# Four layers on eight cores: the small-head attentions make all keys in their head, and the value matmuls stand behind the next pair of scores

## The chip, the cores and the metric

The kernel runs on the 8 cores of one Trainium2 chip. Each core computes one of eight sequences, with no exchange between cores. The time is that of the slowest core, in microseconds, as the median of several executions.

## The reference

Per core, x is 256 x 128 and the context is 1601 x 64. Four layers follow one another, each a cross attention on the context and a feed-forward part, each behind a layer norm:

```python
    x = x + _L0_xattn_ref(_layernorm(x), ctx_512, ...)   # 16 heads of 8
    x = x + _L0_ffn_ref(_layernorm(x), ...)              # attention over heads, 8 experts
    x = x + _L1_xattn_ref(_layernorm(x), ctx_512, ...)   # 16 heads of 64
    x = x + _L1_ffn_ref(_layernorm(x), ...)              # quantised linears, convolution
    x = x + _L2_xattn_ref(_layernorm(x), ctx_512, ...)   # 1 head of 128
    x = x + _L2_ffn_ref(_layernorm(x), ...)              # 8 routed experts
    x = x + _L3_xattn_ref(_layernorm(x), ctx_512, ...)   # 16 heads of 8
    x = x + _L3_ffn_ref(_layernorm(x), ...)              # 32 routed experts
```

An attention is `softmax(q k^T * scale) v`, in float32. In layers 0 and 3 the heads have 8 columns (`small_attention`, stages a0 and a3). In layer 1 the projections are folded into query and output (`folded_attention`, stage a1, the context attention), so that keys and values are the context itself.

## The kernel before

Eight stages run one after another: a0, f0, a1, f1, a2, f2, a3, f3. Each is a block in which the five engines have their own instruction lists; a barrier stands between blocks. In every attention one list of steps with due times (`Plan`, `timed`) is sorted once; each engine runs its share of it in that order, and waits on counters for what it needs. The unit of due time is one tile of 128 keys; there are KT = 13.

**The small-head attention.** Sixteen heads make G = 4 groups of HG = 4; a group's queries lie in 32 rows per head as fp16 parts (high, low, high, and one row for the negated row maximum). The 256 queries make QT = 2 blocks of 128. So there are 8 units u, group u // 2 and block u % 2, each with these steps:

- M, 13 matmuls (four heads by three pieces of 512 keys and one for the rest) for scores with queries in rows, whose maxima VectorE takes (L673); they run one unit ahead. MF collects and negates the maxima, Q2 turns them on TensorE (L489) and ScalarE copies four single rows into the queries (L588).
- S, 7 chunks of two key tiles: scores with keys in rows (L421), into one of SB = 2 slots `ps_s`; ScalarE takes the exponential (L559) into one of PB = 4 buffers.
- PV, the value matmuls of a chunk (L441, fp32), all into `ps_o`; A copies the result (L595). T, W and O, for the last group's two units, normalise, project and add to x.

K projects the keys of a group, in two halves of 801 and 800 columns (L389, L390). It borrows a slot of the scores. ScalarE copies the half as fp16 (L541), and KD on VectorE puts the low parts in (L644, `scalar_tensor_tensor` from the slot). The slot is free only then, and the next scores wait for that. V makes the values the same way. Q1 projects a group's queries (L483), ScalarE writes them in two forms (L579, L581), and QD on GpSimd adds these in four dependent steps of 32 rows (L724), after which M may start. K and Q1 of group 0 run in the head, ahead of unit 0; those of groups 1 to 3 are spread over the units before they are needed.

E splits the weights of the expert layer two stages on into fp16 parts, in 16 jobs of 256 KB or so through three buffers: ScalarE rounds every other one of the 12 weight jobs (`ExpertSplit.round`, L207), GpSimd does the rest (L223, L226, L229) and frees the buffer for the next load, which SyncE issues.

**The context attention** has 8 units (two heads, all queries) with the same kinds of steps: two matmuls per tile of scores (L1122, L1123), values (L1135), maxima (L1146, L1261), and GpSimd adds the exponentials up (L1307, L1311).

**Layer norms.** VectorE takes the moments, ScalarE the root of the variance, VectorE the reciprocal. ScalarE's functions come in tables; a change of table is a load of its own in the trace (ACT_TABLE_LOAD). The exponentials have another table than the root.

In the due times the value matmuls of chunks k and k + 1 come half a step behind the scores of chunk k + 2:

```python
            for k in range(NCH):
                timed += [(base + 2 * k - 2, dict(kind="S", chunk=k, queries=q2, **f)),
                          (base + 2 * min(k | 1, NCH - 1) + 0.5 + 0.01 * (k % 2), dict(kind="PV", chunk=k, **f))]
```

Of the kernel before, what the change touches and what calls it, by code (L numbers as in the profile page):

```python
# [12 lines left out]
F16 = mybir.dt.float16  # L13
# [103 lines left out]

def layer_norm(nc, g, name, ahead):
# [50 lines left out]
class ExpertSplit:  # L169

# [27 lines left out]
    def by_scalar(self, job):  # L198

        return job % 2 == 0 and len(self.jobs[job][3]) == 2  # L200
# [8 lines left out]
    def rest(self, pool, job):  # L209
# [9 lines left out]
        if self.by_scalar(job):  # L219

            pool.wait_ge(self.rounded, job // 2 + 1)
# [10 lines left out]
def small_attention(nc, g, name, w, ahead, scale, experts, first=None):  # L232
# [13 lines left out]
    with ExitStack() as c:  # L246
# [9 lines left out]
        k16, v = sb("k16", [P, G, LK], F16), sb("v", [P, KT, H * HV])  # L256
        stats, xn = sb("stats", [P, NT, 6]), sb("xn", [P, NT, D])
        qf, qneg, q16 = sb("qf", [P, S]), sb("qneg", [P, S], F16), sb("q16", [P, G, HG, S], F16)
# [12 lines left out]
        kj, k_high, kc, vj, vf = sem("k_made"), sem("k_high"), sem("k_split"), sem("v_made"), sem("v_out")  # L271
# [19 lines left out]
        timed = []  # L291
        for h in range(2):
            timed += [(head - 1 + 0.1 * h, dict(kind="K", g=0, half=h)), (head - 0.5 + 2 * h, dict(kind="KD", g=0, half=h))]
        for k in range(len(SIXES)):
            timed.append((head + 1.2 + 2 * k, dict(kind="V", six=k)))
        for n in range(1, G):
            for h in range(2):
                when = -3.1 + 4 * h if n == 1 else 2 * KT * (n - 1) - 8 + 6 * h
                timed += [(when, dict(kind="K", g=n, half=h)), (when + 2.5, dict(kind="KD", g=n, half=h))]
        for u in range(G * QT):  # L300
# [5 lines left out]
            if f["q"] == 0:  # L306
                timed += [(window - 6, dict(kind="Q1", g=f["g"])), (window - 5.9, dict(kind="QD", g=f["g"]))]
# [3 lines left out]
            for k in range(NCH):  # L311
                timed += [(base + 2 * k - 2, dict(kind="S", chunk=k, queries=q2, **f)),
                          (base + 2 * min(k | 1, NCH - 1) + 0.5 + 0.01 * (k % 2), dict(kind="PV", chunk=k, **f))]
            timed.append((base + KT - 0.4, dict(kind="A", **f)))
            if f["g"] == G - 1:
                timed += [(base + KT + 1.6, dict(kind="T", **f)), (base + KT + 4.6, dict(kind="W", **f)), (base + KT + 6.6, dict(kind="O", **f))]
        timed.append((4, dict(kind="B")))
        timed += [(KT * (0.5 + 7 * k / len(split.jobs)), dict(kind="E", job=k)) for k in range(len(split.jobs))]
        incs = {"S": dict(qk=1, ex=1), "PV": dict(pv=1), "M": dict(mm=1, mr=1), "MF": dict(nm=1), "K": {}, "KD": {}, "V": {},
# [5 lines left out]
        turns = [op for op in plan.steps if op["kind"] in ("S", "K", "V")]  # L325
# [49 lines left out]
        def _(pe):  # L375
# [34 lines left out]
            def emit(op):  # L410
# [33 lines left out]
                elif k == "M":  # L444
                    if op["first"]:

                        pe.wait_ge(qb, op["g"] + 1)
                    if op["q"] == 0 and op["j"] == 0 and op["piece"] < 2:

                        pe.wait_ge(kc, 2 * op["g"] + op["piece"] + 1)  # L450
# [56 lines left out]
        def _(act):  # L507
# [29 lines left out]
            def keys_out(op):  # L537
# [3 lines left out]
                nc.scalar.activation(k16[:, op["g"], c0:c0 + n], op["slot"][:, 0:n], ACT.Copy).then_inc(k_high, 1)  # L541
# [8 lines left out]
            def emit(op):  # L550
# [22 lines left out]
                elif k == "Q1":  # L573

                    act.wait_ge(mj, at(op, "mj"))
                    if op["g"]:

                        act.wait_ge(qb, op["g"])
                    nc.scalar.activation(qneg[:, :], op["bank"][:, 0:S], ACT.Identity, bias=bqn[:, op["g"]:op["g"] + 1],  # L579
                                         scale=g.cols[:, 9:10]).then_inc(qx, 1)  # L580
# [1891 lines left out]
```

## Time and profile before

| | us |
|---|---|
| median of 3 executions | 633.47 |
| lowest and highest | 633.02, 634.0 |
| the profiled execution | 634.94 |
| its span on the slowest core, core 4 | 633.1 |
| spans of the eight cores | 627.1 to 633.1 |
| mean granted clock of TensorE, of full | 0.846 to 0.856 |

The span is the time from the first to the last instruction on a core. Times in views are from its start. TensorE's clock has two levels, 1.2 and 2.4 GHz; the views give the granted share, 0.50 or 1.00, as a mean over a stretch. PE is TensorE's matmuls, PEld its weight loads, DVE VectorE, ACT ScalarE, POOL GpSimd and SP SyncE. Matmuls are pipelined and their ends are modelled, so the distance between two starts says more than a duration.

### The profile page before, as it was taken

To read this page: it belongs to the slowest core of one execution; us is meant where nothing else is said; L and a number is where in the kernel's file an instruction comes from. 1 tells how busy PE (TensorE), PEld (TensorE's weight loads), DVE (VectorE), ACT (ScalarE), POOL (GpSimd) and SP (SyncE) were. 2 spreads that over 40 slices of the span, in tenths; PEclk is the share of its full clock that TensorE was granted. 3 is DMA by queue.
4 is the path that set the end of the run, shared out by engine and by line. 5 is a ranking of instruction groups with operands and counts; after the bars stand their busy time and mean duration, and the time that the engine had idled before them with its cause. 6 is when DMAs were issued, how large, how long until landed. Compare 5 with 4: busy or idle time off the path is not lost. (4 is left out here: it accounts for less than half of the span.)

```text
span 633.1 us, 10362 instructions; the slowest of 8 cores (627.1 to 633.1 us)
## 1 busy us (share of the span) xinstructions
PE 481.1 (76%) x3866; PEld 241.2 (38%) x3866; DVE 356.0 (56%) x735; ACT 307.7 (49%) x520; POOL 277.2 (44%) x216
## 2 busy tenths in 40 slices
PE   1798989945744899999999733485945889899586
PEld 0333334422621345455445322133623334344254
DVE  4867667513935855655563046224645777684174
ACT  4367667741335244434444303333651777677553
POOL 3127558202700088777778900030541376591024
PEclk9979899985556999999999955565976899899799
DMA  7202110022001000000000000001010011110000
GB/s 170 77 2 58 28 51 23 6 59 47 0 0 34 1 2 1 1 1 1 1 1 2 1 11 0 1 1 57 2 54 0 3 55 39 52 39 22 1 1 9
DMA packets 10623, 14.42 MB, mean 23 GB/s; under 512 B 3451, under 2 KB 5506, under 8 KB 10446
## 3 DMA queue, kind: packets, MB, share of 16 engines
q1 hardware_dynamic: 10254, 12.94, 7.6%
q10 hardware_dynamic: 320, 0.82, 0.7%
q8 instruction: 31, 0.51, 0.3%
q14 instruction: 18, 0.15, 0.1%
HBM read 13.62 MB, written 0.13 MB: 22 GB/s over the span
## 5 line engine op out<-in xcount | busy, mean ns | idle before, releaser
L673 DVE TENSOR_REDUCE a_mx<-a_ps_m 128x1 f32<-128x512 f32 x192 | 127.0, 689 | 54.3 <-PE a_ps_m L455 53.4
L559 ACT ACTIVATE a_prob<-a_ps_s 128x1024 f32<-128x1024 f32 (+1 forms) x112 | 105.6, 961 | 47.5 <-PE a_ps_s L421 46.3
L1261 DVE TENSOR_REDUCE a_mx<-a_ps_m 128x1 f32<-128x400 f32 (+1 forms) x128 | 69.8, 571 | 41.4 <-PE a_ps_m L1146 40.1
L1209 ACT ACTIVATE a_prob<-a_ps_s 128x1024 f32<-128x1024 f32 (+1 forms) x56 | 53.5, 961 | 71.5 <-PE a_ps_s L1123 71.3
L455 PE MATMUL a_ps_m<-a_k,a_q 128*128 128x512 f16 (+1 forms) x256 | 78.7, 358 | 8.7 <-POOLq L727 5.4
L1311 POOL TENSOR_TENSOR a_sum_w<-a_sum_w,a_prob 128x1024 f32<-128x1024 f32 x32 | 75.2, 2350 | 12.5 <-ACT a_prob L1209 9.3
L421 PE MATMUL a_ps_s<-a_q,a_k 128*128 128x512 f16 (+1 forms) x208 | 66.3, 397 | 14.2 <-DVE a_k L644 13.9
L441 PE MATMUL a_ps_o<-a_prob,a_v 128*9 128x128 f32 (+1 forms) x1664 | 67.2, 279 | 0.7 <-ACT a_prob L559 0.7
L724 POOL TENSOR_TENSOR a_q<-a_qf,a_qneg 32x256 f16<-32x256 f32 x32 | 21.4, 669 | 77.9 <-ACT a_qf L581 61.4
L1135 PE MATMUL a_ps_o<-a_prob,ctx_v 128*64 128x256 f32 (+1 forms) x416 | 52.0, 387 | 0.0
L441 PEld LDWEIGHTS a_ps_o<-a_prob,a_v 128*9 128x9 f32 (+1 forms) x1664 | 35.1, 91 | 40.9 <-issue 32.5
L1307 POOL TENSOR_TENSOR a_sum_w<-a_prob 128x1024 f32<-128x1024 f32 x8 | 18.9, 2357 | 64.1 <-ACT a_prob L1209 64.1
L226 POOL TENSOR_SCALAR a_raw_w<-a_raw_w 128x512 f32<-128x512 f32 (+1 forms) x24 | 36.7, 1529 | 20.7 <-ACT f_w L207 19.1
L1146 PE MATMUL a_ps_m<-ctx_a,a_q_a 128*128 128x400 f16 (+1 forms) x128 | 41.3, 345 | 3.3 <-DVE a_mx L1261 1.6
L1123 PE MATMUL a_ps_s<-a_q_b,ctx_b 65*128 65x512 f16 (+1 forms) x104 | 39.5, 380 | 0.0
L1122 PE MATMUL a_ps_s<-a_q_a,ctx_a 128*128 128x512 f16 (+1 forms) x104 | 39.5, 379 | 0.0
L455 PEld LDWEIGHTS a_ps_m<-a_k,a_q 128*128 128x128 f16 x256 | 21.9, 100 | 44.6 <-issue 19.9
L1135 PEld LDWEIGHTS a_ps_o<-a_prob,ctx_v 128*64 128x64 f32 (+1 forms) x416 | 27.0, 136 | 22.6 <-issue 11.1
L2154 POOL TENSOR_TENSOR f_h<-f_h 128x256 f16<-128x256 f32 x33 | 22.1, 670 | 28.6 <-ACT f_h L2140 27.9
L421 PEld LDWEIGHTS a_ps_s<-a_q,a_k 128*128 128x128 f16 (+1 forms) x208 | 17.9, 102 | 33.3 <-DVE a_k L644 18.0
L229 POOL TENSOR_TENSOR f_w<-a_raw_w,f_w 128x512 f16<-128x512 f32 (+1 forms) x24 | 28.5, 1187 | 2.0
L1563 POOL TENSOR_TENSOR f_prod<-f_qkv 128x1152 f32<-128x1152 f32 x2 | 7.0, 3504 | 39.9 <-DVE f_qkv L1594 39.9
(365 smaller groups left out, 778.3 us busy)
## 6 DMA issues: line engine op xcount, KB each, us to landing
a_raw_w<-in_f_wg SPq DMA_DIRECT2D x7, 256.0 KB, 5.5
a_raw_w<-in_f_wu SPq DMA_DIRECT2D x7, 256.0 KB, 3.6
a_raw_w<-in_f_wd SPq DMA_DIRECT2D x7, 256.0 KB, 3.0
weights<-in_a_wk_a SPq DMA_DIRECT2D x2, 256.0 KB, 7.0
weights<-in_a_wq SPq DMA_DIRECT2D x2, 256.0 KB, 8.6
weights<-in_f_we SPq DMA_DIRECT2D x1, 512.0 KB
weights<-in_a_wq SPq DMA_DIRECT2D x1, 512.0 KB, 4.8
weights<-in_a_wo SPq DMA_DIRECT2D x1, 512.0 KB, 7.6
```

Source lines behind the costliest of these rows:

```text
L421: r = nc.tensor.matmul(slot[0:n, i * N:(i + 1) * N], k16[:, op["g"], t * P:t * P + n], q16[:, op["g"], :, op["q"] * P:(op["q"] + 1) * P], ...
L441: r = nc.tensor.matmul(ps_o[W * j:W * j + HV, 0:P], v[0:n, t, h0:h0 + HV], prob[0:n, m % PB, i * N + j * P:i * N + (j + 1) * P], start=t = ...
L455: r = nc.tensor.matmul(bank[:, i * n:(i + 1) * n], q16[:, op["g"], op["j"] + i, op["q"] * P:(op["q"] + 1) * P], k16[:, op["g"], k0:k0 + n] ...
L559: nc.scalar.activation(prob[0:n, m % PB, 0:width], op["slot"][0:n, 0:width], ACT.Exp).then_inc(ex, 1)
L673: nc.vector.reduce_max(mx[:, op["par"], op["j"], op["piece"]:op["piece"] + 1], bank[:, 0:n], AX.X).then_inc(mr, 1)
L1122: nc.tensor.matmul(slot[0:n, bank], g.ctx_a[:, t * P:t * P + n], q_a[:, op["par4"], :], start=True, stop=False)
L1123: r = nc.tensor.matmul(slot[0:n, bank], g.ctx_b[0:C1, t * P:t * P + n], q_b[:, op["par4"], :], start=False, stop=True)
L1135: r = nc.tensor.matmul(ps_o[DC * j:DC * j + DC, 0:S], g.ctx_v[0:n, t, :], prob[0:n, m % PB, i * N + j * S:i * N + (j + 1) * S], start=t == ...
L1146: nc.tensor.matmul(ps_m[(op["count"]["mm"] - 1) % MB][:, 0:n], q_a[:, op["par4"], q0:q0 + P], g.ctx_a[:, k0:k0 + n], start=True, stop=True ...
L1209: nc.scalar.activation(prob[0:n, m % PB, 0:width], ps_s[m % SB][0:n, 0:width], ACT.Exp).then_inc(ex, 1)
L1261: nc.vector.reduce_max(mx[:, op["q"], op["j"], op["piece"]:op["piece"] + 1], ps_m[(op["count"]["mm"] - 1) % MB][:, 0:n], AX.X).then_inc(mr, 1)
L1311: nc.gpsimd.tensor_tensor(dst, dst, prob[:, m % PB, :], ALU.add).then_inc(sp_, 1)
```

## The change

In the small-head attentions:

- All keys are projected in the head. Group 0 goes as before (its split on VectorE is now the step K0). For groups 1 to 3 ScalarE copies a half as float32 into `kf`, which frees the slot, and GpSimd splits it (KD: a scale into `kneg`, an add into `k16`).
- The queries of groups 1 to 3 are projected in the head too, in one step QA with three matmuls in one slot; ScalarE writes one form, GpSimd makes the other. Unit 0's first maxima wait for their own head's queries instead of all four.
- The value matmuls of a pair of chunks come two due units later, behind the next pair of scores; A, T, W and O follow. V, the split of its weights and E get new due times.
- ScalarE rounds all 12 weight jobs.

In the context attention the value matmuls come two due units later too, A 2.3 and N 1.0 later. At the end of ScalarE's list of every stage but the last, `root_ready` takes a root of one column into a tile that nobody reads.

```diff
+def root_ready(nc, g):
+    nc.scalar.activation(g.root[:, :], g.cols[:, 0:1], ACT.Sqrt)
...
     def by_scalar(self, job):
-        return job % 2 == 0 and len(self.jobs[job][3]) == 2
+        return len(self.jobs[job][3]) == 2
...
+        timed += [(head - 3, dict(kind="Q1", g=0)), (head - 2.9, dict(kind="QD", g=0))]
         for h in range(2):
-            timed += [(head - 1 + 0.1 * h, dict(kind="K", g=0, half=h)), (head - 0.5 + 2 * h, dict(kind="KD", g=0, half=h))]
-        for k in range(len(SIXES)):
-            timed.append((head + 1.2 + 2 * k, dict(kind="V", six=k)))
+            timed += [(head - 1 + 0.1 * h, dict(kind="K", g=0, half=h)), (head - 0.5 + 2 * h, dict(kind="K0", half=h))]
+        timed.append((head + 0.5, dict(kind="QA")))
         for n in range(1, G):
             for h in range(2):
-                when = -3.1 + 4 * h if n == 1 else 2 * KT * (n - 1) - 8 + 6 * h
-                timed += [(when, dict(kind="K", g=n, half=h)), (when + 2.5, dict(kind="KD", g=n, half=h))]
+                timed += [(head + 1.5 + 1.4 * (2 * (n - 1) + h), dict(kind="K", g=n, half=h)), (head + 1.6 + 1.4 * (2 * (n - 1) + h), dict(kind="KD", g=n, half=h))]
+            timed.append((head + 1.7 + 1.4 * (2 * (n - 1) + 1), dict(kind="QD", g=n)))
+        for k in range(len(SIXES)):
+            timed.append((head + 9.9 + 1.4 * k, dict(kind="V", six=k)))
...
-            if f["q"] == 0:
-                timed += [(window - 6, dict(kind="Q1", g=f["g"])), (window - 5.9, dict(kind="QD", g=f["g"]))]
...
-                          (base + 2 * min(k | 1, NCH - 1) + 0.5 + 0.01 * (k % 2), dict(kind="PV", chunk=k, **f))]
-            timed.append((base + KT - 0.4, dict(kind="A", **f)))
+                          (base + 2 * min(k | 1, NCH - 1) + 2.5 + 0.01 * (k % 2), dict(kind="PV", chunk=k, **f))]
+            timed.append((base + KT + 1.9, dict(kind="A", **f)))
...
-        timed += [(KT * (0.5 + 7 * k / len(split.jobs)), dict(kind="E", job=k)) for k in range(len(split.jobs))]
+        timed += [(KT * (1.8 + 5.8 * k / len(split.jobs)), dict(kind="E", job=k)) for k in range(len(split.jobs))]
...
             if prior and prior["kind"] == "S":
                 engine.wait_ge(ex, at(prior, "ex"))
+            elif prior and prior["kind"] == "K" and prior["g"] == 0:
+                engine.wait_ge(k_zero, prior["half"] + 1)
             elif prior and prior["kind"] == "K":
-                engine.wait_ge(kc, 2 * prior["g"] + prior["half"] + 1)
+                engine.wait_ge(k_out, 2 * prior["g"] + prior["half"] - 1)
+            elif prior and prior["kind"] == "QA":
+                engine.wait_ge(q_out, G - 1)
...
-                        pe.wait_ge(qb, op["g"] + 1)
+                        if op["u"]:
+                            pe.wait_ge(qb, op["g"] + 1)
+                    if op["u"] == 0 and op["piece"] == 0:
+                        pe.wait_ge(q_step, op["j"] + 1)
...
+                elif k == "QA":
+                    slot_free(pe, op)
+                    for n in range(1, G):
+                        r = nc.tensor.matmul(op["slot"][:, (n - 1) * S:n * S], wq[:, n, :], g.xnT[:, 0, :], start=True, stop=True)
+                    r.then_inc(qj, 1)
...
-                nc.scalar.activation(k16[:, op["g"], c0:c0 + n], op["slot"][:, 0:n], ACT.Copy).then_inc(k_high, 1)
+                if op["g"] == 0:
+                    nc.scalar.activation(k16[:, 0, c0:c0 + n], op["slot"][:, 0:n], ACT.Copy).then_inc(k_high, 1)
+                else:
+                    nc.scalar.activation(kf[:, 2 * op["g"] - 2 + op["half"], 0:n], op["slot"][:, 0:n], ACT.Copy).then_inc(k_out, 1)
...
+                elif k == "QA":
+                    act.wait_ge(qj, 1)
+                    for n in range(1, G):
+                        nc.scalar.activation(qf[:, n, :], op["slot"][:, (n - 1) * S:n * S], ACT.Identity, bias=bqs[:, n:n + 1],
+                                             scale=g.cols[:, 1:2]).then_inc(q_out, 1)
...
-            values_split()
...
+                elif k == "K0":
+                    if first:
                         keys_split(op)
+                    if op["half"] == 1:
+                        values_split()
...
+                        pool.wait_ge(q_out, op["g"])
+                        nc.gpsimd.tensor_scalar(qneg[:, :], qf[:, op["g"], :], g.cols[:, 3:4], None, ALU.mult).then_inc(qx, 1)
+                        pool.wait_ge(qx, op["g"] + 1)
...
+                elif k == "KD":
+                    i, n = 2 * op["g"] - 2 + op["half"], HALVES[op["half"]][1]
+                    pool.wait_ge(k_out, i + 1)
+                    if i:
+                        pool.wait_ge(kc, i)
+                    nc.gpsimd.tensor_scalar(kneg[:, 0:n], kf[:, i, 0:n], g.cols[:, 2:3], None, ALU.mult).then_inc(kn, 1)
+                    pool.wait_ge(kn, i + 1)
+                    c0 = HALVES[op["half"]][0]
+                    nc.gpsimd.tensor_tensor(k16[:, op["g"], c0:c0 + n], kf[:, i, 0:n], kneg[:, 0:n], ALU.add).then_inc(kc, 1)
...
-                timed += [(base + 2 * k - 2, dict(kind="S", chunk=k, queries=q2, **f)), (base + 2 * min(k | 1, NCH - 1) + 0.5 + 0.01 * (k % 2), dict(kind="PV", chunk=k, **f))]
-            timed += [(base + KT - 0.4, dict(kind="A", **f)), (base + KT + 3.2, dict(kind="N", **f)), (base + KT + 11.2, dict(kind="O", **f))]
+                timed += [(base + 2 * k - 2, dict(kind="S", chunk=k, queries=q2, **f)), (base + 2 * min(k | 1, NCH - 1) + 2.5 + 0.01 * (k % 2), dict(kind="PV", chunk=k, **f))]
+            timed += [(base + KT + 1.9, dict(kind="A", **f)), (base + KT + 4.2, dict(kind="N", **f)), (base + KT + 11.2, dict(kind="O", **f))]
```

## Rows read from the trace of the kernel before

**Rows 1.** ScalarE's timeline in the two small-head attentions: start, duration, what, idle before.
```profile
32.56 1.02 ACT L559 ACTIVATE a_prob<-a_ps_s 128x1024 f32<-128x1024 f32 x1 [0.44 <-PE a_ps_s L421]
...
121.89 1.09 ACT L588 ACTIVATE a_q<-a_ps_m 1x128 f16<-1x128 f32 x4
...
124.59 0.27 ACT L595 ACTIVATE a_acc<-a_ps_o 128x128 f32<-128x128 f32 x1
...
132.68 0.28 ACT L595 ACTIVATE a_acc<-a_ps_o 128x128 f32<-128x128 f32 x1 [0.53 <-PE a_ps_o L441]
...
493.72 1.02 ACT L559 ACTIVATE a_prob<-a_ps_s 128x1024 f32<-128x1024 f32 x1 [0.44 <-PE a_ps_s L421]
...
589.83 0.28 ACT L595 ACTIVATE a_acc<-a_ps_o 128x128 f32<-128x128 f32 x1 [0.53 <-PE a_ps_o L441]
```

**Rows 2.** Windows, first attention, four units with keys: length, busy per engine, clock, DMA.
```profile
62.82:76.90 14.08, 12.62 (x141) 5.30 (x142) 9.24 (x16) 9.19 (x16) 6.63 (x7) 0.88 0.05 19
...
sum 54.98, PE 49.45 PEld 20.87 DVE 38.45 ACT 38.17 POOL 34.95; mean PE 12.36 PEld 5.22 DVE 9.61 ACT 9.54 POOL 8.74
```

**Rows 3.** Windows, first attention, a unit without keys.
```profile
100.99:111.44 10.45, 10.28 (x138) 4.43 (x137) 8.62 (x15) 8.05 (x14) 9.57 (x8) 1.00 0.04 9
```

**Rows 4.** Waits of TensorE in the two loops: total, times, longest.
```profile
PE a_ps_s L421 <- DVE a_k L644: 6.7, 5, 1.7
...
PE a_ps_s L421 <- DVE a_k L644: 7.2, 6, 1.7
```

**Rows 5.** Timeline of the two heads, all engines.
```profile
13.08 1.19 PE L483 MATMUL a_ps_m<-xnT,weights 128*128 128x256 f32 x2 [5.87 <-ACT xnT L524]
...
17.72 1.04 DVE L644 SCALAR_TENSOR_TENSOR a_k<-a_k,cols,a_ps_s 128x801 f16<-128x801 f16 x1
...
31.46 1.06 PE L421 MATMUL a_ps_s<-a_q,a_k 128*128 128x512 f16 x2
...
470.89 0.61 PE L389 MATMUL a_ps_s<-ctx_a,a_wk_a 128*128 128x512 f16 x1 [6.14 <-DVE a_wk_b L628]
...
472.20 0.63 PE L389 MATMUL a_ps_s<-ctx_a,a_wk_a 128*128 128x512 f16 x1
```

**Rows 6.** Windows, context attention, one unit.
```profile
253.69:272.51 18.82, 18.41 (x115) 9.62 (x115) 10.91 (x24) 8.30 (x11) 14.29 (x8) 1.00 0.00 1
```

**Rows 7.** TensorE's timeline in a unit without keys.
```profile
106.15 0.62 PE L441 MATMUL a_ps_o<-a_prob,a_v 128*9 128x128 f32 x16
...
106.71 0.39 PE L455 MATMUL a_ps_m<-a_k,a_q 128*128 128x512 f16 x1
...
106.93 0.59 PE L421 MATMUL a_ps_s<-a_q,a_k 128*128 128x512 f16 x2
```

**Rows 8.** Groups of ScalarE, first loop: count, busy, mean ns, idle before.
```profile
L207 ACT ACTIVATE f_w<-a_raw_w 128x512 f16<-128x512 f32 x6 | 3.7, 624 | 0.0
```

**Rows 9.** Windows, second attention's head.
```profile
470.80:474.00 3.20, 3.11 (x10) 1.49 (x10) 0.65 (x2) 1.06 (x2) 0.00 (x0) 0.50 0.06 24
```

**Rows 10.** Groups of GpSimd, first loop.
```profile
L226 POOL TENSOR_SCALAR a_raw_w<-a_raw_w 128x512 f32<-128x512 f32 x12 | 17.9, 1489 | 10.5 <-ACT f_w L207 9.6 <-POOL a_q L724 0.4
L229 POOL TENSOR_TENSOR f_w<-a_raw_w,f_w 128x512 f16<-128x512 f32 x12 | 13.9, 1156 | 1.0
...
L724 POOL TENSOR_TENSOR a_q<-a_qf,a_qneg 32x256 f16<-32x256 f32 x12 | 8.0, 670 | 32.5 <-ACT a_qf L581 23.2 <-ACT a_qneg L579 8.6
```

**Rows 11.** The page, DMA issues: count, KB each, median us to landing.
```profile
a_raw_w<-in_f_wg SPq DMA_DIRECT2D x7, 256.0 KB, 5.5
```

**Rows 12.** Timeline of the end of the first attention and the next stage's start.
```profile
135.26 0.28 ACT L599 ACTIVATE a_onT<-a_ps_m 128x128 f32<-128x128 f32 x1 [2.30 <-PE a_ps_m L498]
...
136.13 0.29 DVE L703 TENSOR_TENSOR x_sb<-a_ps_m,x_sb 128x128 f32<-128x128 f32 x1 [1.36 <-PE a_ps_m L501]
...
137.31 1.28 ACT L1390 ACT_TABLE_LOAD   x1 [1.77 <-PEq L72]
...
137.75 0.30 DVE L1371 BATCH_NORM_AGGREGATE mv<-f0m_stats 128x2 f32<-128x6 f32 x2
```

More of the change, by code:

```diff
@@ L219, in rest @@
         if self.by_scalar(job):
-            pool.wait_ge(self.rounded, job // 2 + 1)
+            pool.wait_ge(self.rounded, job + 1)
         else:
@@ L324, in small_attention @@
         sides = {(op["kind"], op["u"]): op for op in plan.steps if op["kind"] == "Q2"}
-        turns = [op for op in plan.steps if op["kind"] in ("S", "K", "V")]
+        turns = [op for op in plan.steps if op["kind"] in ("S", "K", "V", "QA")]
         for i, op in enumerate(turns):
@@ L575, in emit @@
                     act.wait_ge(mj, at(op, "mj"))
[L576 to L580, printed above, removed]
-                    nc.scalar.activation(qf[:, :], op["bank"][:, 0:S], ACT.Identity, bias=bqs[:, op["g"]:op["g"] + 1],
-                                         scale=g.cols[:, 1:2]).then_inc(mf, 1)
+                    nc.scalar.activation(qneg[:, :], op["bank"][:, 0:S], ACT.Identity, bias=bqn[:, 0:1], scale=g.cols[:, 9:10]).then_inc(qx, 1)
+                    nc.scalar.activation(qf[:, 0, :], op["bank"][:, 0:S], ACT.Identity, bias=bqs[:, 0:1], scale=g.cols[:, 1:2]).then_inc(mf, 1)
+                elif k == "QA":
[3 more added lines that the diff above has]
+                                             scale=g.cols[:, 1:2]).then_inc(q_out, 1)
                 elif k == "Q2":
@@ L601, in _ @@
             plan.run(emit)
+            root_ready(nc, g)
         @block.vector
@@ L639, in keys_split @@
             def keys_split(op):
-                dve.wait_ge(k_high, 2 * op["g"] + op["half"] + 1)
+                dve.wait_ge(k_high, op["half"] + 1)
                 c0, n = HALVES[op["half"]]
-                part = k16[:, op["g"], c0:c0 + n]
-                nc.vector.scalar_tensor_tensor(part, part, g.cols[:, 2:3], [k["slot"] for k in turns if k["kind"] == "K" and (k["g"], k["half"]) == (op["g"], op["half"])][0][:, 0:n],
-                                               ALU.mult, ALU.add).then_inc(kc, 1)
+                part = k16[:, 0, c0:c0 + n]
+                nc.vector.scalar_tensor_tensor(part, part, g.cols[:, 2:3], turns[op["half"]]["slot"][:, 0:n], ALU.mult, ALU.add).then_inc(k_zero, 1)
             if not first:
@@ L673, in emit @@
                         nc.vector.reduce_max(mx[:, op["par"], op["j"], op["piece"]:op["piece"] + 1], bank[:, 0:n], AX.X).then_inc(mr, 1)
-                elif k == "KD":
-                    if first or op["g"]:
+                elif k == "K0":
+                    if first:
                         keys_split(op)
+                    if op["half"] == 1:
+                        values_split()
                 elif k == "MF":
@@ L944, in _ @@
             plan.run(emit)
+            root_ready(nc, g)
         @block.vector
@@ L2140, in _ @@
                     nc.scalar.activation(h1[:, m % HB, :], h[:, m % 2, :], ACT.Copy).then_inc(cast, 1)
+            if ahead:
+                root_ready(nc, g)
             act.wait_ge(down, NC + HB)
@@ L2316, in network @@
         g.rstdt = g.rstd[:, :].rearrange("p (b q) -> p q b", q=QT)
+        g.root = sb("root", [P, 1])
         g.rms, g.rrms = sb("rms", [P, NT]), sb("rrms", [P, NT])
```

31 lines of the change are left out of this document (22 added, 9 removed).

## Prediction

> **What bounds the kernel now.** I read the busy time by stretch first, then the waits of TensorE, then the timeline around both. The two small-head attentions run 8 units of work each (4 groups of heads by 2 blocks of queries). Their loop runs from the first exponential to the last accumulator copy: 32.56 to 132.96 us in the first, 493.72 to 590.11 in the second, so 100.4 and 96.4 us [rows 1]. The units inside are of two kinds, and the reader should see that in the windows. Four units in a row take 54.98 us, 13.2 to 14.1 each [rows 2]: in these the next group's keys are projected. A unit without keys takes 10.45 us from one copy of row maxima to the next (100.99 to 111.44) [rows 3]. In the last unit, which has no maxima to make for a successor, the copies are 8.1 us apart (124.59 to 132.68) [rows 1].
>
> The waits say why: TensorE's scores wait for VectorE's second half of the keys (the line that splits them, L644) for 6.7 and 7.2 us [rows 4]. The keys borrow one of the two score slots, and the slot is free only when ScalarE has copied them and VectorE, which takes its row maxima in order, has come round to the 1.04 us split [rows 5]. What the wait table shows is only part: the projection's own matmuls, the query projection and a granted clock of 0.88 in some of these units [rows 2] make up the rest. In the 10.45 us units the matmul row is busy for 10.28 us at a granted clock of 1.00, the level of 2.4 GHz [rows 3]; VectorE has 8.62 and ScalarE 8.05. I take this as what a unit costs once nothing stalls it.
>
> The context attention is another matter: a steady unit of it is 18.82 us, of which 18.41 are matmuls at clock 1.00 [rows 6].
>
> **The change, part by part.** *Keys and queries made in the head.* Out of the loop go, per attention, six key halves, three query projections, six VectorE splits and the slot waits. Then the loop is seven units at one pace, the last at 8.1, and some 0.5 us from a unit's first exponential into its cadence. At 10.45 that is 81.8 us. Two things move the pace. The value matmuls go behind the next pair of scores, so the first scores of a unit now come with hardly anything between them and the four one-row copies of the negated maxima (1.09 us on ScalarE, queued behind an exponential [rows 1]); before, two value chunks of 0.56 us each covered them [rows 7]. By the order of the queue I expect 0.6 us of that to show, and 0.4 us to come back, since the same value matmuls now cover the wait for the maxima themselves. Bounds: nothing, or the whole 1.1. ScalarE also gets six more roundings of expert weights per attention, 0.62 us each [rows 8]; spread over the units that is about 0.5 us in each, against the 2.4 us it has free [rows 3]. I take 10.6, hence 7 x 10.6 + 8.6 = 82.8 us, and the loops give 17.6 + 13.6 = 31.2 us.
>
> *What the heads pay.* A key half costs 1.31 us of TensorE where the granted clock is 0.50, 1.2 GHz (470.89 to 472.20) [rows 5, 9], half of that at the upper level. A query projection costs up to 1.19 us (13.08) [rows 5]. Six halves and three projections are therefore 11.4 us at the lower level, 5.7 at the upper, laid between the thirteen maxima matmuls of unit 0. Those are VectorE's: 12 reductions set that pace today, so part of the new matmuls is hidden. But the order is rigid. All three query projections stand between the first and the second maxima matmul, so VectorE idles for them; in the first attention the first new key half must also wait until VectorE has split the last old one, behind that second maximum. Against it, the first maxima no longer wait for the four GpSimd steps that build the queries but for one of them: three of 0.67 us less, 2.0 us [rows 10]. In the second attention the old keys are split long before; in the first they are not (the split starts at 17.72 [rows 5]), so it gets hardly any of this. Bounds: nothing, or all 11.4. I take 5 us for the first head (its first scores start at 31.46 now [rows 5]) and 1 for the second.
>
> *GpSimd* takes over the split of six halves, and its cover is time. A half is a scale and an add on 801 columns. From 1.49 and 1.16 us for 512 columns [rows 10] that is 2.33 + 1.81 = 4.1 us; two halves and a query group (a scale of half of 1.49, four steps of 0.67) come to 11.7, with the gaps between dependent steps 12.5 us. A group is needed every two units, 21.2 us, the first some 18 us after its first keys are copied (10 us of head, 8 of loop). So GpSimd isn't late. Next in its queue stand the expert weights, which start only behind the third group, 37 us after the first keys. The fourth expert load needs the first buffer back: 2.75 us more, and 5.5 us from issue to landing [rows 11], 45 us after the first keys, while ScalarE reaches that job about 42 us after them. ScalarE then stands about 3 us, TensorE less, since the order gives it some 4 us of work meanwhile that needs no new exponential. I charge 0.5 us per attention; bounds 0 and 3.
>
> *The square root's table.* Each stage's first act is a layer norm, whose ScalarE step loads a table for 1.28 us at 137.31, while VectorE has the moments at 138.05 [rows 12]. Loaded at the end of the stage before, it saves 138.59 - 138.05 = 0.5 us, not 1.28, in eight places: 4.0 us. It costs where ScalarE ends the stage. In the small attentions the last copy ends at 135.54 and VectorE at 136.42; a load and a one-column activation after the copy end near 137.0, so these two stages end 0.6 us later. Elsewhere VectorE, GpSimd or TensorE work on behind ScalarE and hide it. Net -2.8 us; bounds -4 and, if the load is made again in the next block, +1.5.
>
> The Trainium skill ("ScalarE: Activation LUTs", What ACT_TABLE_LOAD costs) speaks against this part: it puts a drain of 1380 ns behind the 1283 ns of a load, 2.66 us for a switch. By that, an estimate from its figures, the two late tails would each cost 1.4 us more, and the sum would stand at about 610.
>
> *The context attention.* Value matmuls are reordered, none removed. TensorE has 0.4 us per unit in which no matmul runs [rows 6], so eight units can give at most 3.3; a new wait could cost as much. I take 0.
>
> **The sum.** -31.2 + 6 + 1 - 2.8 = -27.0 us. The profiled execution took 634.94 us (633.1 of span, 1.8 around it), which gives 607.9; it was 1.5 us above the median of the runs, 633.47, so against that I forecast 606.5, said as **607 us**, with 600 to 614 for this case alone.
>
> **The rivals.**
> (a) *The heads give back more.* If the head's matmuls stay at 1.2 GHz and VectorE idles for all of them, each head pays the whole 11.4 us: 607 + 17 = 624, or about 616 if one does. For it: the second attention's head ran at 0.50 [rows 9]. Against it: that stretch had holes, and the new one has none.
> (b) *The pace isn't the floor.* Start to start, 512 columns take 0.22 us and a value chunk 0.56 [rows 7]: 25 x 0.22 + 6.5 x 0.56 + 0.3 = 9.4 us of a unit's 10.45. If the reordering takes out the holes between them, fourteen units gain 0.7 to 1.2 us each: 590 to 597. Against it: the holes sit at the change from one kind of matmul to the other, and there are as many as before. The Trainium skill ("Perfetto Trace Analysis", Identifying the Most-Contended Engine) is on this side: matmul occupancy is not a good measure of the distance to the limit. The 10.28 of 10.45 above is such an occupancy.
> (c) *The copies of the maxima show whole.* A wait of 1.1 us instead of a net 0.15 in fourteen units: 607 + 13 = 620. For it: nothing stands between any more. Against it: the maxima themselves are ready earlier.
> (d) *Slower: GpSimd becomes the bound.* Maxima and scores of the next group wait for its 12.5 us per group. It is hidden up to 21.2 us, 1.7 times my figure. To eat all 27 us over six groups it must take 25.7, 2.05 times; at three times it is 607 + 6 x 16.3 = 705. Against it: its operations keep their mean within the groups shown [rows 10], all beside a busy VectorE.
> (e) *The context attention is disturbed*: 0.4 to 0.5 us more in each of its 8 units, 611.
> The table loads being repeated, the part that could fail to do what it says, is 612.
>
> **How the numbers follow.** Forecast 0.62 (with the 611 and 612 cases in it); (a) 0.13; (b) 0.09; (c) 0.08; (d) 0.03; others, from several small waits, 0.05. To leave out no more than 2 in 10 the range reaches into (a) and (b) and over one bad head: **594 to 621 us**. 0.2% is about what a measurement of this kernel can tell from no change. Only (d) and half of the others reach 632: faster 0.95, same 0.02, slower 0.03.
>
> **What would show it.** The loops: copies of the accumulator 10.4 to 10.8 us apart in all units from the second, no wait of scores on a key split, granted clock 1.00 throughout. The heads: first exponential near 37.5 us in the first attention, and in the second about 1 us later from the stage's start than now; maxima starting one GpSimd step after the queries. GpSimd: key halves of 4.1 us, done some 37 us after they begin, no wait of maxima on it. Tables: no load ahead of a layer norm but the very first, moments to square root without a gap, and 0.6 us more at the end of the two small attentions. Wrong would be: units above 11 us with TensorE waiting for ScalarE's copies, a head more than 8 us longer, or ScalarE standing at an expert load for more than 4 us.

## The result, and the profile after

The changed kernel takes 619.14 us (median of 4 executions, 618.15 to 620.06) against 633.74 us for the kernel before on the same chip (median of 4, 633.02 to 637.31): a ratio of 0.9758, 95% interval 0.9717 to 0.98. It is 14.6 us faster. That lies in the stated range, but 12 us above the 607 said and outside the likeliest case's own 600 to 614. The profiled execution took 619.9 us. Of all executions in this document one is left out, 647.57 us of the kernel with shorter reductions below, in which cores 0 to 3 ran at a lower granted clock than the others.

The first view is the spans of the cores. The slowest core is another one than before, and it stands 5 us behind the median of the eight, 612.9.

```profile
core 3: 618.1 us, clock 0.858
core 4: 610.4 us, clock 0.865
```

So stages are compared as medians over the cores. A stage counts from the start of its layer norm's first moments to that of the next stage's (the first from the start of the program). Worked out from these starts, in us (the expectations below read the same starts to one decimal, so they can differ by 0.1):

```
        a0     f0     a1     f1    a2    f2    a3     f3    sum
before  133.9  61.1   171.8  29.5  33.2  33.0  128.4  38.2  629.1
after   124.0  61.9   178.8  29.5  32.0  33.7  115.4  37.7  613.0
```

The two small-head attentions, a0 and a3, give 22.9 us. The context attention, a1, takes 6.9 back. These are the starts for a1 and for f1 behind it, on core 4 before and on core 3 after:

```profile
L1238 DVE BATCH_NORM_AGGREGATE mv<-a_stats x2: 165/174/182, 199.0 to 199.1; 128x2 f32<-128x6 f32 x2
L1371 DVE BATCH_NORM_AGGREGATE mv<-f1m_stats x2: 165/174/182, 370.8 to 370.9; 128x2 f32<-128x6 f32 x2
...
L1288 DVE BATCH_NORM_AGGREGATE mv<-a_stats x2: 164/173/182, 188.0 to 188.1; 128x2 f32<-128x6 f32 x2
L1421 DVE BATCH_NORM_AGGREGATE mv<-f1m_stats x2: 164/174/183, 366.8 to 366.9; 128x2 f32<-128x6 f32 x2
```

**The loops.** ScalarE's timeline, as in [rows 1], from the first exponentials to the last accumulator copy of each small-head attention:

```profile
37.79 2.85 ACT L585 ACTIVATE a_prob<-a_ps_s 128x1024 f32<-128x1024 f32 x3 [0.70 <-PE a_ps_s L432]
...
120.44 0.28 ACT L622 ACTIVATE a_acc<-a_ps_o 128x128 f32<-128x128 f32 x1 [0.65 <-PE a_ps_o L452]
...
490.94 2.85 ACT L585 ACTIVATE a_prob<-a_ps_s 128x1024 f32<-128x1024 f32 x3 [0.70 <-PE a_ps_s L432]
...
574.71 0.28 ACT L622 ACTIVATE a_acc<-a_ps_o 128x128 f32<-128x128 f32 x1 [0.65 <-PE a_ps_o L452]
```

That is 82.9 and 84.0 us here, 82.7 and 83.7 at the median of the cores; 82.8 was forecast. One unit, from one accumulator copy to the next, answers to [rows 3]:

```profile
50.70:61.35 10.65, 10.17 (x139) 4.42 (x138) 8.49 (x15) 8.16 (x15) 10.02 (x7) 1.00 0.01 2
```

The waits of TensorE in the two loops, as in [rows 4], no longer name a split of keys. The wait for the copies of the maxima, forecast at 0.6 us for each unit, is 4.4 us over eight in the first, 0.55 each, and 5.0 in the second (0.2 in each before):

```profile
PE a_ps_s L432 <- ACT a_q L615: 4.4, 8, 0.9
...
PE a_ps_s L432 <- ACT a_q L615: 5.0, 8, 1.1
```

**GpSimd** makes a key half in 2.30 + 1.67 = 3.97 us; 4.1 was forecast from [rows 10]. No matmul of the maxima waits for it in the loops.

```profile
L771 POOL TENSOR_SCALAR a_kneg<-a_kf,cols 128x801 f16<-128x801 f32 x3 | 6.9, 2302 | 8.1 <-ACT a_kf L567 7.6 <-POOL a_q L760 0.5
...
L775 POOL TENSOR_TENSOR a_k<-a_kf,a_kneg 128x801 f16<-128x801 f32 x3 | 5.0, 1670 | 0.2
```

**The heads.** From a stage's first moments to its first exponential the first attention takes 32.0 us at the median of the cores, 27.6 before; the second 26.3 against 27.2. The second's timeline shows the price of the rigid order. The three query projections (L482, six matmul records of fp32) stand between the first two matmuls of the maxima, and VectorE idles 2.29 us for them:

```profile
475.79 0.61 PE L473 MATMUL a_ps_m<-a_k,a_q 128*128 128x512 f16 x1 [1.91 <-POOL a_q L760]
...
476.19 2.77 PE L482 MATMUL a_ps_s<-xnT,weights 128*128 128x256 f32 x6
...
478.75 0.63 PE L473 MATMUL a_ps_m<-a_k,a_q 128*128 128x512 f16 x1
...
479.42 0.69 DVE L698 TENSOR_REDUCE a_mx<-a_ps_m 128x1 f32<-128x512 f32 x1 [2.29 <-PE a_ps_m L473]
```

**The tail of the first attention and the next layer norm**, ScalarE's timeline, as in [rows 12]: the load stands behind the last copy, and the root of the next stage needs none.

```profile
123.02 0.28 ACT L626 ACTIVATE a_onT<-a_ps_m 128x128 f32<-128x128 f32 x1 [2.30 <-PE a_ps_m L521]
123.31 1.28 ACT L121 ACT_TABLE_LOAD   x1
124.61 0.20 ACT L121 ACTIVATE root<-cols 128x1 f32<-128x1 f32 x1
126.46 0.30 ACT L1440 ACTIVATE std<-mv,cols 128x2 f32<-128x2 f32 x1 [1.65 <-DVE mv L1421]
```

**The context attention.** One steady unit answers to [rows 6]: 19.96 us instead of 18.82, at the same granted clock of 1.00. TensorE's matmuls are no more than before, but it waits:

```profile
247.66:267.62 19.96, 18.66 (x115) 9.58 (x114) 10.87 (x24) 8.23 (x12) 14.28 (x7) 1.00 0.00 0
```

Between 208 and 357 us TensorE's matmuls have a single kind of wait, that of a matmul of the maxima for an older reduction, 14 times. In the same part of the stage before (219 to 361 us) they had a single one too, for the collected maxima of a unit. The two lines, before and after:

```profile
PE a_ps_w L1166 <- DVE a_negm L1266: 1.8, 7, 0.4
...
PE a_ps_m L1195 <- DVE a_mx L1311: 8.4, 14, 0.7
```

The timeline of TensorE and VectorE shows one of the two places in a unit, beginning with the last score of a chunk. Two matmuls of the maxima follow it. The reduction of the first starts at 248.80 and takes a third of 1.59, so it ends near 249.4; the third matmul, for which there is no third buffer (MB = 2 in this stage), starts at 249.44. Behind it stand the scores of the next chunk.

```profile
248.22 0.38 PE L1172 MATMUL a_ps_s<-a_q_b,ctx_b 65*128 65x512 f16 x1
248.43 0.50 PE L1195 MATMUL a_ps_m<-ctx_a,a_q_a 128*128 128x401 f16 x2
248.80 1.59 DVE L1311 TENSOR_REDUCE a_mx<-a_ps_m 128x1 f32<-128x401 f32 x3 [0.84 <-PE a_ps_m L1195]
249.44 0.34 PE L1195 MATMUL a_ps_m<-ctx_a,a_q_a 128*128 128x400 f16 x1 [0.50 <-DVE a_mx L1311]
249.62 0.38 PE L1171 MATMUL a_ps_s<-a_q_a,ctx_a 128*128 128x512 f16 x1
```

### The profile page after: what moved, and what is told of

The parts are those of the page before. It is cut to its first block and busy times, and to the rows that moved or that the text cites. A ratio compares the mean times of both kernels' runs of the same rounds, so it can differ in the third digit from the quotient of the medians.

```text
span 618.1 us, 10377 instructions; the slowest of 8 cores (610.4 to 618.1 us)
## 1 busy us (share of the span) xinstructions
PE 473.3 (77%) x3866; PEld 241.2 (39%) x3866; DVE 343.5 (56%) x723; ACT 314.3 (51%) x534; POOL 311.3 (50%) x234
## 5 line engine op out<-in xcount | busy, mean ns | idle before, releaser
L585 ACT ACTIVATE a_prob<-a_ps_s 128x1024 f32<-128x1024 f32 (+1 forms) x112 | 105.2, 961 | 27.1 <-PE a_ps_s L432 25.0
L473 PE MATMUL a_ps_m<-a_k,a_q 128*128 128x512 f16 (+1 forms) x256 | 74.6, 344 | 3.3 <-POOL a_q L760 1.9
L432 PE MATMUL a_ps_s<-a_q,a_k 128*128 128x512 f16 (+1 forms) x208 | 63.5, 381 | 10.2 <-ACT a_q L615 9.3
L452 PE MATMUL a_ps_o<-a_prob,a_v 128*9 128x128 f32 (+1 forms) x1664 | 64.2, 274 | 0.0
L1195 PE MATMUL a_ps_m<-ctx_a,a_q_a 128*128 128x400 f16 (+1 forms) x128 | 40.6, 345 | 11.1 <-DVE a_mx L1311 10.0
L1184 PEld LDWEIGHTS a_ps_o<-a_prob,ctx_v 128*64 128x64 f32 (+1 forms) x416 | 26.6, 136 | 21.0 <-issue 9.9
L771 POOL TENSOR_SCALAR a_kneg<-a_kf,cols 128x801 f16<-128x801 f32 (+1 forms) x12 | 27.5, 2292 | 13.4 <-ACT a_kf L567 11.2
L1195 PEld LDWEIGHTS a_ps_m<-ctx_a,a_q_a 128*128 128x128 f16 x128 | 13.0, 101 | 40.3 <-DVE a_mx L1311 25.8
```

What stands on the lines that cost most here:

```text
L432: r = nc.tensor.matmul(slot[0:n, i * N:(i + 1) * N], k16[:, op["g"], t * P:t * P + n], q16[:, op["g"], :, op["q"] * P:(op["q"] + 1) * P], ...
L452: r = nc.tensor.matmul(ps_o[W * j:W * j + HV, 0:P], v[0:n, t, h0:h0 + HV], prob[0:n, m % PB, i * N + j * P:i * N + (j + 1) * P], start=t = ...
L473: r = nc.tensor.matmul(bank[:, i * n:(i + 1) * n], q16[:, op["g"], op["j"] + i, op["q"] * P:(op["q"] + 1) * P], k16[:, op["g"], k0:k0 + n] ...
L585: nc.scalar.activation(prob[0:n, m % PB, 0:width], op["slot"][0:n, 0:width], ACT.Exp).then_inc(ex, 1)
L1184: r = nc.tensor.matmul(ps_o[DC * j:DC * j + DC, 0:S], g.ctx_v[0:n, t, :], prob[0:n, m % PB, i * N + j * S:i * N + (j + 1) * S], start=t == ...
L1195: nc.tensor.matmul(ps_m[(op["count"]["mm"] - 1) % MB][:, 0:n], q_a[:, op["par4"], q0:q0 + P], g.ctx_a[:, k0:k0 + n], start=True, stop=True ...
```

## The experiments

**The context attention: what costs the 6.9 us?** Four kernels, each the changed one with one edit.

*All three due times put back.*

```diff
-    ... (base + 2 * min(k | 1, NCH - 1) + 2.5 + 0.01 * (k % 2), dict(kind="PV", ...
-    timed += [(base + KT + 1.9, dict(kind="A", **f)), (base + KT + 4.2, dict(kind="N", **f)), ...
+    ... (base + 2 * min(k | 1, NCH - 1) + 0.5 + 0.01 * (k % 2), dict(kind="PV", ...
+    timed += [(base + KT - 0.4, dict(kind="A", **f)), (base + KT + 3.2, dict(kind="N", **f)), ...
```

> The changed kernel with the context attention's three due times (values, A, N) put back as they were before. Theory 1 (the later values cause the loss): the stage, 178.8 us in the changed kernel and 171.8 before, goes back to about 171.3 (171.8 less 0.5 for the table load ahead of its layer norm), and the whole to about 611.5. Rival (the loss has nothing to do with these due times, for instance the clock or the stage before): the stage stays at 178 to 179 and the whole at 619.

Measured: 611.45 us, ratio to before 0.9631 (0.9603 to 0.9658); the stage takes 171.5 us at the median of the cores (171.4 to 171.7), a unit 18.81. On its slowest core the wait of the maxima is 0.5 us in place of 8.4:

```profile
PE a_ps_m L1195 <- DVE a_mx L1311: 0.5, 1, 0.5
```

So the three due times cost 7.2 us, and with them put back the gain over the kernel before is 23.

*Only the value matmuls put back.*

> Only the value matmuls of the context attention put back; A and N keep their later due times. Theory 1: the stage is at 171 to 172 us, as with all three put back. Rival (the moved side steps A and N are what costs, since they use the bank of the next query projection): the stage stays above 177.

Measured: 610.86 us (one run), the stage 172.3 us on the median core, just above the 171 to 172 of theory 1. The value matmuls account for 6.5 us of the 7.2; the later A and N for 0.7.

*Values one chunk at a time, still late.*

```diff
-    ... (base + 2 * min(k | 1, NCH - 1) + 2.5 + 0.01 * (k % 2), dict(kind="PV", ...
+    ... (base + 2 * k + 2.5, dict(kind="PV", ...
```

> In the context attention each chunk's value matmuls stand at 2k + 2.5 by themselves instead of two chunks together at the later one's time: still behind the next scores, but every two units of due time hold some. Theory 1 (where scores follow one another without value matmuls, TensorE comes to the next maximum before VectorE has emptied one of the two banks): TensorE's waits for reductions, 8.4 us over eight units in the changed kernel, fall under 3 us and the stage to 171 to 174. Rival (the values being late is what costs, by holding the buffers of the exponentials): half of the chunks are as late as now, the stage stays at 176 to 179.

Measured: 611.06 us (one run), the stage 170.7, better than with the old order. The wait is 0.5 us, once:

```profile
PE a_ps_m L1195 <- DVE a_mx L1311: 0.5, 1, 0.5
```

Four of the seven chunks of a unit are as late as in the changed kernel, so lateness by itself can't be what costs; the stretches without value matmuls are what is gone. The stage is shorter than with the old order since the wait for the collected maxima, 2.2 us in the run with all three due times put back, is gone too.

*Shorter reductions, no matmul moved.*

```diff
-    ... ps_m[(op["count"]["mm"] - 1) % MB][:, 0:n], AX.X) ...
+    ... ps_m[(op["count"]["mm"] - 1) % MB][:, 0:n // 2], AX.X) ...
```

> VectorE's maxima in the context attention take the first half of each piece of keys only, so half of the columns are left out of the maximum; no matmul moves. A reduction should take about 0.36 us instead of 0.57 (0.69 for 512 columns and 0.57 for 400 give 1.07 ns for each column). Theory 1 (VectorE sets the pace in stretches without value matmuls): the stage falls from 178.8 to 171 to 173 though the values stay late. Rivals (lateness itself, or the side steps): it stays at 177 to 179.

Measured: 614.66 us (one run), the stage 173.5 us, just above the 171 to 173 of theory 1 and far from the rivals' 177. The reduction has the expected length, and the wait falls from 8.4 to 5.5:

```profile
L1311 DVE TENSOR_REDUCE a_mx<-a_ps_m 128x1 f32<-128x200 f32 x108 | 36.8, 362 | 54.6 <-PE a_ps_m L1195 53.9
...
PE a_ps_m L1195 <- DVE a_mx L1311: 5.5, 14, 0.5
```

A shorter reduction shortens the wait without ending it (a unit is 19.32 us): the third matmul still can't start before the first's reduction has ended. It now starts 0.80 us behind the pair ahead of it, 1.01 in the changed kernel. Together the four show the cause. A third buffer for the maxima, which would test it directly, was not tried.

**The small-head attentions: what is the place of the values worth?** From here the base is the kernel with single chunks in the context attention, whose second small-head attention takes 115.6 us.

*Values where they stood before the change.*

```diff
-    ... (base + 2 * min(k | 1, NCH - 1) + 2.5 + 0.01 * (k % 2), dict(kind="PV", ...
-    timed.append((base + KT + 1.9, dict(kind="A", **f)))
-    timed += [(base + KT + 3.6, dict(kind="T", **f)), (base + KT + 6.6, dict(kind="W", **f)), (base + KT + 8.6, dict(kind="O", **f))]
+    ... (base + 2 * min(k | 1, NCH - 1) + 0.5 + 0.01 * (k % 2), dict(kind="PV", ...
+    timed.append((base + KT - 0.4, dict(kind="A", **f)))
+    timed += [(base + KT + 1.6, dict(kind="T", **f)), (base + KT + 4.6, dict(kind="W", **f)), (base + KT + 6.6, dict(kind="O", **f))]
```

> On top of the kernel with single value chunks in the context attention: in the two small-head attentions the value matmuls (with A, T, W, O) stand where they stood before the change; keys and queries stay in the head. The second of these attentions takes 115.7 us now. The prediction's step (0.6 us of each unit's wait for the copies of the maxima shows, 0.4 comes back): TensorE's wait of the first scores for these copies, 4.4 us in eight units, is nearly gone, the units fall from 10.65 to about 10.45 and the stage to 114.0 to 114.6. Rival (the later values are what the gain of these loops comes from): units of over 11 us and a stage of 118 or more.

Measured: 608.67 us (one run); three of the second attention's units take 10.44 to 10.52, as expected, but the stage only falls to 115.0, short of the 114.0 to 114.6. What the later place saves shows too: TensorE waits 2.0 us in eight units for the maxima themselves here, 0.25 each, where 0.4 was forecast. And one interval is 12.1 to 12.8 us long, because ScalarE stands at an expert load:

```profile
ACT f_w L212 <- DMA a_raw_w<-in_f_wg: 1.6, 1, 1.6
```

*Values one chunk at a time.* The same line as in the context attention, changed in the small-head one.

> On top of the kernel with single value chunks in the context attention: the small-head attentions' value matmuls go one chunk at a time too, at 2k + 2.5. Then one chunk (0.56 us) stands between the turning of the maxima and the first scores, which now wait 0.55 us for them. If that wait is what the later values cost there: the units fall from 10.65 to about 10.1 us and the second attention from 115.7 to 111.5 to 112.5. Rival (the unit has another floor, VectorE's maxima or ScalarE): the wait goes and another takes its place, and the stage stays at 115 to 116.

Measured: 607.94 us (one run); units of 10.30 (10.1 was expected), the start of the loop up to the first accumulator copy from 12.4 to 11.7, and yet the stage at 115.7. TensorE's wait for the copies is 0.9 us in eight units. The gain goes into ScalarE's stand at the fourth expert load, which grows with it:

```profile
ACT f_w L212 <- DMA a_raw_w<-in_f_wg: 2.7, 1, 2.7
```

The load's buffer comes free when GpSimd has finished the first expert job behind the keys. That time is set in the head, so faster units only arrive earlier at the same wait: counted from the stage's first moments, GpSimd starts its first expert job at 54.0 to 54.2 us in this run and in its base alike, and ScalarE's fourth rounding starts at 59.6 to 60.0 here and at 59.5 to 60.1 in the base, on all cores.

*Then the expert jobs later.*

```diff
-    ... (KT * (1.8 + 5.8 * k / len(split.jobs)), dict(kind="E", job=k)) ...
+    ... (KT * (2.6 + 5.0 * k / len(split.jobs)), dict(kind="E", job=k)) ...
```

> On top of the kernel with single value chunks in all three attentions: the expert-weight jobs get due times from 2.6 units on instead of 1.8. There the fourth unit of the second small-head attention... that is its third interval, takes 13.1 us instead of 10.3, and ScalarE stands 2.7 us at the fourth load. If this stall is what ate the gain of the single chunks: no wait of ScalarE on a load, all intervals at 10.3 to 10.8, the stage from 115.8 to 112.9 to 113.3. Rival (the stall only moves to a later job, since GpSimd frees the buffers at the same rate): the stage stays above 115.

Measured: 605.34 us (one run), the stage 113.3 to 113.4 on all cores, 2.3 less. The interval that had been 13.1 us is 10.30, and no wait of ScalarE for a load is left. ScalarE's timeline, three accumulator copies:

```profile
500.80 0.27 ACT L622 ACTIVATE a_acc<-a_ps_o 128x128 f32<-128x128 f32 x1
511.10 0.27 ACT L622 ACTIVATE a_acc<-a_ps_o 128x128 f32<-128x128 f32 x1
521.38 0.27 ACT L622 ACTIVATE a_acc<-a_ps_o 128x128 f32<-128x128 f32 x1
```

*Roundings shared again.*

```diff
-        return len(self.jobs[job][3]) == 2
+        return job % 2 == 0 and len(self.jobs[job][3]) == 2
...
-            pool.wait_ge(self.rounded, job + 1)
+            pool.wait_ge(self.rounded, job // 2 + 1)
```

> On top of the kernel with single value chunks in the context attention: ScalarE rounds every other weight job again, as before the change, and GpSimd the rest. Prediction's step (six more roundings on ScalarE lie beside other work): the second attention stays within 0.5 us of 115.7. Rival 1 (they cost their 3.7 us): 112 to 113. Rival 2 (GpSimd is short of time, 1.5 us more in six jobs holds buffers longer and ScalarE stands longer at the loads): 117 or more.

Measured: 611.48 us (one run), the second attention 117.3 (116.6 to 119.1). It is rival 2: ScalarE stands up to 3.8 us at one load, and TensorE's scores 3.1 us behind it. Giving all roundings to ScalarE was worth 1.7 us here, since it shortens GpSimd's jobs: those with a rounding have one operation of 1.49 us more.

```profile
ACT f_w L212 <- DMA a_raw_w<-in_f_wu: 3.8, 1, 3.8
PE a_ps_s L432 <- ACT a_prob L585: 3.1, 1, 3.1
```

**The heads.**

```diff
-timed.append((head + 0.5, dict(kind="QA")))
+timed.append((head + 9.8, dict(kind="QA")))
```

> On top of the kernel with single value chunks in the context attention: the three query projections of the later groups go behind the key halves in the head instead of between the first and the second matmul of the maxima. VectorE's gap there is 2.3 us. Prediction's step (the rigid order makes the head pay for them): the second attention's stage falls by 1.5 to 2.5 us from 115.7, the first by as much from 124. Rival (the head is bound by TensorE's own work at the lower clock): no change beyond 0.5 us.

Measured: 604.56 us (one run); the first attention 122.7 (124.4 in the base) and the second 114.7 (115.6), less than the 1.5 to 2.5 expected from the second. And the second's head isn't shorter: 26.5 to 27.8 us by core, 26.3 in the base. VectorE's gap only moves, to a later reduction, behind the same three projections:

```profile
472.64 1.29 DVE L698 TENSOR_REDUCE a_mx<-a_ps_m 128x1 f32<-128x512 f32 x2 [1.67 <-PE a_ps_m L473]
```

What the second attention gains is 1.4 us in its loop, since GpSimd starts on the keys earlier: its first expert job starts at 52.0 us from the first moments instead of 54.1, and the late expert load no longer holds the units (10.65 to 10.68). The first head does get shorter, 31.0 us at the median of the cores against 32.6; but the other runs, which leave this head's order as it is, have medians of 31.6 to 33.4 (31.2 with all that helped, below), so the gain is known to about a microsecond only. The stages' gains make 2.7 us of the 6.5 by which the whole is below the base; 1.9 more are f0, which has the shorter of its lengths (see the last section) on seven cores here and on one in the base, and the rest is which cores are slow in these two runs.

**The tables.**

```diff
-    nc.scalar.activation(g.root[:, :], g.cols[:, 0:1], ACT.Sqrt)
+    pass
```

> On top of the kernel with single value chunks in the context attention: the one-column square root at the end of the stages is left out. Prediction's step: 0.5 us more ahead of each layer norm in seven stages and 0.6 us less at the end of the two small-head attentions, 2.8 us more in all: the stage after the context attention the same within 0.2, that attention 0.5 more, the last stage 37.7 to 38.2. Rival (by the drain that the Trainium skill gives a load, each hidden load saves more than a microsecond): a microsecond or more in each of these stages.

Measured: 614.22 us (one run). By stage, against the base: f0 0.8 more, the context attention 0.5, a2 0.5, f3 0.5, the second attention 0.3 less, f1 and f2 the same within 0.1. About 2.0 us, where 2.8 were forecast; the rival's microsecond shows in no stage. (The first attention, 0.4 more, is left out: its tail is 0.6 shorter, and its head is one of those that differ from run to run.) From the last accumulator copy to the next stage's moments the small-head attentions take 5.4 us with the load and 4.8 without: the forecast 0.6.

**All that helped, together.**

> Single value chunks in all three attentions, the query projections behind the keys, the expert jobs later. If the gains add: context attention 170.7, the second small-head attention 26.6 of head, 80.8 of loop and 5.5 of tail, 112.9; the first 121 at the median of the cores; the whole 604.6 less 3.2, about 601.5. Rival (one of the waits returns in another place): 604 to 606.

Measured: 605.05 us (604.31 to 606.1), ratio to before 0.9534 (0.9518 to 0.955): faster than both kernels, 14 us under the changed one. It is the rival's figure. The context attention came out as added up, the first attention 0.9 above (121.9) and the second 1.2 (114.1: its head 27.1 for 26.6, its loop 81.6 for 80.8, as long as with the expert jobs later alone). And the sum mixed two measures: 601.5 is what the median core's span came to, while the slowest core's is what counts. Two of the parts alone, the queries behind the keys (604.56) and the expert jobs later (605.34, with single chunks), were as fast in one run each, so the times do not show that the gains add.

## Why the prediction was too low

**The loops: right in level, too large as a gain.** The forecast length, 82.8 us, is close to the measured 82.7 and 83.7. The pace was right too: in the run with the queries behind the keys, where the expert load hardly holds anything, the copies of the row maxima in the second attention are 9.30 us apart once, then five times 10.62 to 10.70, for the 10.6 forecast, and at last 10.23. (The accumulator copies, named as the sign, are less even there: 10.65, 10.68, 10.67, 11.16, 10.13, 9.57 and 6.88 us apart.) The step that failed is "100.4 and 96.4 us [rows 1]" as what it replaces: 100.4 was the slowest core's loop. The eight cores had 95.4 to 100.4 there, median 97.4, and in the changed kernel all have 82.4 to 83.3. So the gain was 14.7 + 12.7 = 27.4 us, where 31.2 were counted. These are the first exponential and the last accumulator copy of the fastest loop before, on core 7:

```profile
30.55 1.02 ACT L559 ACTIVATE a_prob<-a_ps_s 128x1024 f32<-128x1024 f32 x1
...
125.70 0.28 ACT L595 ACTIVATE a_acc<-a_ps_o 128x128 f32<-128x128 f32 x1 [0.53 <-PE a_ps_o L441]
```

Of the four units with keys, which the prediction puts at 13.2 to 14.1, the last took 14.6.

**The heads: right in the first, better in the second.** +4.4 us for 5, and -0.9 for +1. About 0.3 of the -0.9 is the table's load, by the run without the roots; the rest was not taken apart.

**GpSimd and the expert load.** Its durations and the late fourth load were seen, the price wasn't. The term "I charge 0.5 us per attention; bounds 0 and 3" was too small: in the run with the queries behind the keys the loops take 82.5 and 82.4 us, so the price was 0.3 in the first attention and 1.3 in the second, 1.5 in all for the 1.0 charged; in the second the interval with the load is 11.6 to 12.2 us in place of 10.68.

**The tables.** 2.0 for 2.8, by the experiment without them. The step "in eight places: 4.0 us" counted one too many: the root stands at the end of seven stages, and the first layer norm keeps its load. So the prediction's own prices make 3.5 - 1.2 = 2.3 us, and the 2.8 of the expectation repeats the slip. The Trainium skill ("ScalarE: Activation LUTs", What ACT_TABLE_LOAD costs) puts a drain of 1380 ns with each load. Here the activation behind the load starts 1.30 us after the load's start, and the tails grew by 0.6, so no such drain shows in these places.

**The context attention: the failed step.** It was "TensorE has 0.4 us per unit in which no matmul runs [rows 6], so eight units can give at most 3.3; a new wait could cost as much. I take 0." The first half bounds a gain and says nothing of a loss; its use as the bound of a loss was an error of reasoning. The loss was 6.9 us. What had to be asked is what the value matmuls covered. The trace before and the kernel had it: VectorE's 0.57 us for each of 16 reductions in a unit, two buffers, and matmuls of the maxima that come every 0.8 of due time. Between value matmuls TensorE takes 0.87 us for a chunk's scores, so where two chunks follow without values, up to three of these matmuls come within a microsecond, and VectorE needs 1.7 for them. The rival (e), 0.4 to 0.5 us more in each unit, had the right place and less than half of the size: a steady unit is 1.14 us longer. The repeated gap is what the Trainium skill ("Perfetto Trace Analysis", Optimization Strategy) calls a consistent bubble, which can mean too few buffers for the next tile. The trace agrees, with 14 waits of up to 0.7 us.

**The account**, in medians over the cores: of 27.0 us forecast 16.1 came. The 10.9 that are missing are 7.4 of the context attention (6.9 lost, and 0.5 of its table counted as a gain), 2.8 of the loops with their expert loads (27.4 gained, 30.2 counted), 2.4 of the five other stages (2.5 counted for tables, 0.1 came), less 1.5 that the two heads did better, their tables included: 11.1, the rest is rounding of medians. The account holds to a microsecond or two: the measured difference of the slowest cores is 14.6, while the medians of the whole spans are 17.9 apart and their means 17.0, since it isn't the same cores that are late in every stage.

Two of the five other stages are longer than before, f0 by 0.8 us and f2 by 0.7, and there it is TensorE's clock. In f2 the fourth group of expert matmuls still runs at the lower clock on seven cores, on three before. From 10.0 us after the stage's first moments, with as much matmul work ahead (5.87 and 5.88 us), the granted clock reads 0.97 on core 0 before and 0.50 on core 2 after:

```profile
441.31:442.71 1.40, 1.10 (x10) 0.62 (x8) 0.50 (x3) 0.26 (x1) 0.00 (x0) 0.97 0.00 0
...
435.90:437.30 1.40, 1.40 (x8) 0.76 (x6) 0.50 (x3) 0.00 (x0) 0.00 (x0) 0.50 0.00 0
```

In f0 six cores have the longer of the two lengths of the last section, one before. No run shows what sets the time of the rise.

The other rivals: heads dearer (a), copies of the maxima showing whole (c) and GpSimd as the bound (d) did not occur. Rival (b), a pace under 10.45, shows only at the two ends of a loop (9.30 and 10.23); the single chunks reach 10.30, not the 9.4 of its sum.

## What to carry to other kernels

When work is moved in an order, ask what it covered where it stood, on every engine that shares the stretch: a few buffers between two engines make their pace local, and an engine with half of its time idle can still set it for three steps. A gain inside a loop can be taken back by a wait whose end is fixed outside of it, such as a buffer that another engine frees; it shows only when the loop gets faster, so look for it again after each gain. And size a stage on all cores, not on the slowest one of the profiled execution, where the time is the slowest core's.

## What the runs showed that was not expected

The same stage takes one of a few lengths, by core and run. The stage f0 of the experiment with the old context order took 59.7 to 60.1 us on six cores and 61.7 to 61.9 on two. In the last 12 us of the stage the granted clock of that run was 0.78 on core 0, with 60.1, and 0.64 on core 1, with 61.9. With several such stages in a row, which core is slowest and by how much differs from run to run by more than several of the effects above; only the stage times separate them.
